# Graph attention on one core: one product tile of four on VectorE, three on ScalarE, and three register reads and one rescale placed elsewhere

## The chip, the cores and the metric

The kernel runs on 1 core of a Trainium2 chip. Its metric is the device time of one execution in microseconds (us); the median of three executions of the kernel before is 3892.24 us.

## The reference

The program is a small graph network: an attention layer over 60000 edges, a mixture of experts, a continuous-filter convolution, and a routed mixture of experts, each added to the node rows `x` (3750 x 256). The change concerns the attention layer alone. Cut to what matters:

```python
feat_all = jnp.einsum('ni,rhid->rnhd', inputs, conv_weights)
feat_src_e = feat_all[edge_type, edge_src]           # gathered rows, 4 heads x 64
e = leaky_relu(el + er, negative_slope=0.2)          # one score per edge and head
m = segment_max(e, edge_dst)
ex = exp(e - m[edge_dst])
denom = segment_sum(ex, edge_dst)
h = segment_sum((ex / denom[edge_dst])[..., None] * feat_src_e, edge_dst)
```

## The kernel before

The edges are sorted by destination into 30 bins of 128 nodes. The stage `attend` goes over 147 groups of K = 4 tiles of 128 edges; all edges of a group fall into one bin, and each group takes a running maximum for its bin, so that sums of earlier groups are scaled down (`keep`) before the new ones are added. The work is written as a software pipeline: at step t, part 0 works on group t, part 1 on group t-1, and so on to part 4 on group t-4. Each engine runs its own in-order program of such steps, `in_steps` unrolls four steps in a hardware loop, and semaphores tie the engines together. The order written by hand in each engine's `step` is thus the order in which the work happens.

In one step the engines do this. GpSimd (POOL) issues four gathers of feature rows into `got` (L811) and one or two scatters of records for a later layer (L816, 1 and 2 in turn); it may fill a `got` slot again when the products of four groups earlier are done. VectorE (DVE) picks the receiver's term (L849, L852), builds the one-hot tile `oh` (L857), adds the gathered score (`z`, L862), forms products for the first `ON_DVE` tiles (L867), adds the old sums (`acc`, L877), reduces the group's maximum over 2048 columns (`tmax`, L884), and from it makes `drop` (L900) and `below` (L905). ScalarE (ACT) turns `below` into exponentials (L926, L928), scales the old sums into `shrunk` (four calls, L934), makes `away` from the one-hot (L940), forms the products of the other tiles (four calls each, L916), copies the transposed one-hot `ohT` (L949), makes `keep` (L957) and copies the transposed scores `eT` (L962). TensorE (PE) transposes `away` into `pT` (L984), sums products into `psum` (L977), multiplies for `er` (L998) and the maximum (L1014), transposes scores (L1006) and spreads all scores of the group into `pmax` with eight matmuls (L1023, L1025).

Two orders matter later. On PE the eight `pmax` matmuls of one step wait for `eT`, and the next step's four transposes into `pT` stand right behind them. On ACT `ohT` waits for those transposes, and what stands between `ohT` and `eT` is one product tile and `keep`, which waits for `drop`.

The bin number of a group is read from memory into a register by `bin_of` (L793) on each engine that addresses `acc`, `mrun` or `er` by bin. `LAST` counts ACT's product calls per group, and PE waits for each tile's four calls before it sums it.

Of the kernel before, what the change touches and what calls it, by code (L numbers as in the profile page):

```python
# [7 lines left out]
ACT = mybir.ActivationFunctionType  # L8
# [25 lines left out]
RELS, HEADS, HD = 8, 4, 64  # L34
# [81 lines left out]
def wait_positive(eng, sem, n):  # L116

    if not isinstance(n, int) or n > 0:
        eng.wait_ge(sem, n)
# [8 lines left out]
def flat(ap, pattern="p a b -> p (a b)"):  # L128
    return ap.rearrange(pattern)
# [598 lines left out]
def attend(nc, c, er, acc, rec1, addr1, table0, table1, feat, bins0):  # L728
# [2 lines left out]

    GROUPS, SLOTS, DEPTH = ET // K, 4, 4
    H1 = HD + 1
    ON_DVE = 2
    LAST = (K - ON_DVE) * HEADS
    ROWS = 2 * K * HEADS
    four = range(SLOTS)
    with Stage(nc, "att") as s:
# [10 lines left out]
        keep = [s.sb(f"keep{u}", [P, HEADS]) for u in four]  # L749
# [9 lines left out]
        shrunk = s.sb("shrunk", [P, HEADS, H1])  # L759
# [14 lines left out]
        me_ready, keep_ready, below_ready, ex_ready = (s.sem(n) for n in ("me_ready", "keep_ready", "below_ready", "ex_ready"))  # L774
# [17 lines left out]
        def bin_of(eng, g):  # L792
            return eng.value_load(bins0[0:1, bass.ds(g, 1)], min_val=0, max_val=NT - 1)  # L793
# [115 lines left out]
        @block.scalar  # L909
        def _(act):  # L910
            def step(t, i, u, parts):
                s1, s2, s3, s4 = ((u - d) % SLOTS for d in (1, 2, 3, 4))

                def products(k):
                    for h in range(HEADS):
                        nc.scalar.activation(f[(u - 3) % 2][:, k, h, 0:HD], got[s3][:, k, h * HD:(h + 1) * HD], ACT.Copy,  # L916
                                             scale=ex[:, k, h:h + 1]).then_inc(last_ready, 1)

                if 4 in parts:
                    bin4 = bin_of(act, t - 4)  # L920
                if 3 in parts:
                    g = t - 3
                    act.wait_ge(below_ready, g + 1)
                    wait_positive(act, f_ready, g)
                    wait_positive(act, last_ready, g * LAST)
                    nc.scalar.activation(ex[:, :, :], below[:, :, :], ACT.Exp).then_inc(ex_ready, 1)  # L926
                    wait_positive(act, sum_ready, g - 1)
                    nc.scalar.activation(f[(u - 3) % 2][:, :, :, HD], below[:, :, :], ACT.Exp).then_inc(col_ready, 1)  # L928
                if 4 in parts:
                    g = t - 4  # L930
                    wait_positive(act, acc_done, g)
                    act.wait_ge(keep_ready, g + 1)
                    for h in range(HEADS):
                        nc.scalar.activation(shrunk[:, h, :], flat(acc[:, bass.ds(bin4, 1), h, :]), ACT.Copy,  # L934
                                             scale=keep[s4][:, h:h + 1]).then_inc(shrunk_ready, 1)
                if 0 in parts:
                    act.wait_ge(oh_ready, t + 1)
                    wait_positive(act, max_ready, t - 3)
                    wait_positive(act, turned, t - 3)
                    nc.scalar.activation(away[u][:, :, :], oh[u][:, :, :], ACT.Identity, bias=c["minus_big"][:, 0:1], scale=BIG).then_inc(away_ready, 1)  # L940
                if 3 in parts:
                    g = t - 3
                    act.wait_ge(ex_ready, g + 1)
                    act.wait_ge(got_s[s3], ((i + 1) if u == 3 else i) * 16 * K)
                    products(ON_DVE)
                if 0 in parts:
                    act.wait_ge(turned, t + 1)
                    wait_positive(act, me_ready, t - 3)
                    nc.scalar.activation(flat(ohT[u][:, :, :]), pT[:, 0:K * P], ACT.Identity, bias=c["ones"][:, 0:1], scale=1.0 / BIG).then_inc(ohT_ready, 1)  # L949
                if 3 in parts:  # L950
                    for k in range(ON_DVE + 1, K):
                        products(k)
                if 2 in parts:
                    g = t - 2
                    act.wait_ge(drop_ready, g + 1)
                    wait_positive(act, shrunk_ready, (g - 3) * HEADS)
                    nc.scalar.activation(keep[s2][:, :], drop[:, :], ACT.Exp).then_inc(keep_ready, 1)  # L957
                if 1 in parts:
                    g = t - 1
                    act.wait_ge(spread_turned, g + 1)  # L960
                    wait_positive(act, max_ready, g - 1)
                    nc.scalar.activation(flat(eT[(u - 1) % 2][:, :, :]), pE[:, 0:HEADS * P], ACT.Copy).then_inc(eT_ready, 1)  # L962

            in_steps(act, step)

        @block.tensor
        def _(pe):
            pe.wait_ge(ready, 12)

            def step(t, i, u, parts):  # L970
                s1, s2, s3 = ((u - d) % SLOTS for d in (1, 2, 3))

                def sums(g, ks):
                    for k in ks:
                        if k >= ON_DVE:
                            pe.wait_ge(last_ready, g * LAST + (k - ON_DVE + 1) * HEADS)
                        ins = nc.tensor.matmul(psum[:, 0:HEADS * H1], oh[s3][:, k, :], flat(f[(u - 3) % 2][:, k, :, :]), start=(k == 0), stop=(k == K - 1))  # L977
                    return ins

                if 0 in parts:  # L980
                    pe.wait_ge(away_ready, t + 1)
                    wait_positive(pe, ohT_ready, t)
                    for k in range(K):
                        ins = nc.tensor.transpose(pT[:, k * P:(k + 1) * P], away[u][:, k, :], c["identb"][:, :])  # L984
                    ins.then_inc(turned, 1)
                    bin0 = bin_of(pe, t)
                if 3 in parts:
                    g = t - 3
                    wait_positive(pe, acc_done, g)
                    pe.wait_ge(col_ready, g + 1)  # L990
                    pe.wait_ge(f_ready, g + 1)
                    sums(g, range(ON_DVE + 1))
                if 0 in parts:
                    pe.wait_ge(ohT_ready, t + 1)
                    wait_positive(pe, picked, t)
                    for k in range(K):
                        for n in range(3):
                            ins = nc.tensor.matmul(per[:, k, 0:RELS * HEADS], ohT[u][:, k, :], flat(erparts[:, n, bass.ds(bin0, 1), :]),  # L998
                                                   start=(n == 0), stop=(n == 2))
                    ins.then_inc(er_ready, 1)  # L1000
                if 1 in parts:
                    g = t - 1
                    pe.wait_ge(e_ready, g + 1)
                    wait_positive(pe, eT_ready, g)
                    for h in range(HEADS):
                        ins = nc.tensor.transpose(pE[:, h * P:(h + 1) * P], spread[s1][:, h, :], c["identb"][:, :])  # L1006
                    ins.then_inc(spread_turned, 1)
                if 2 in parts:
                    g = t - 2
                    pe.wait_ge(m_ready, g + 1)  # L1010
                    wait_positive(pe, below_ready, g)
                    for k in range(K):
                        for n in range(2):
                            ins = nc.tensor.matmul(pme[:, k, 0:HEADS], ohT[s2][:, k, :], mparts[:, n, :], start=(n == 0), stop=(n == 1))  # L1014
                    ins.then_inc(me_ready, 1)
                if 3 in parts:
                    sums(t - 3, range(ON_DVE + 1, K)).then_inc(sum_ready, 1)
                if 1 in parts:
                    g = t - 1
                    pe.wait_ge(eT_ready, g + 1)  # L1020
                    wait_positive(pe, tmax_ready, g)
                    for k in range(K):
                        nc.tensor.matmul(pmax[:, k, :, :], away[s1][:, k, :], bcast(c["identb"][:, :], [[0, HEADS], [1, P]]),  # L1023
                                         start=True, stop=False)
                        ins = nc.tensor.matmul(pmax[:, k, :, :], select[:, k:k + 1].broadcast_to([ROWS, P]), eT[(u - 1) % 2][:, :, :],  # L1025
                                               start=False, stop=True)
                    ins.then_inc(max_ready, 1)

            in_steps(pe, step)

# [1010 lines left out]
```

## Time and profile before

| | us |
|---|---|
| median of 3 executions (3892.16 to 3896.67) | 3892.24 |
| the profiled execution, whole | 3890.25 |
| its span, first to last instruction | 3888.5 |
| attention steps: first to last `tmax` reduction | 729.6 to 1792.2 |
| mean granted TensorE clock over the span | 0.854 |

### The profile page before, as it was taken

Reading aid. Unit: us, or ns where it says so; the run is one execution under the profiler, and the core shown is the slowest. Engines: PE = TensorE matmul, PEld = TensorE weight load, DVE = VectorE, ACT = ScalarE, POOL = GpSimd, SP = SyncE. Lnnn points to the kernel's source line nnn. Section 1 sums busy time; section 2 is a strip of 40 time slices with the busy share of each in tenths; the row PEclk is TensorE's granted clock in tenths of the full one; section 3 lists DMA queues with packets and bytes.
Section 4 is the critical chain, followed back from the end, with each engine's and each line's share of the span. In section 5 each row is a group of like instructions: output and inputs, shape, how many; then the busy total and the mean of one; then the engine's idle time right before and its main releaser. Section 6 shows DMA issues by size and latency. Waiting matters only on the chain. (4 is left out here: it accounts for less than half of the span.)

```text
span 3888.5 us, 66101 instructions
## 1 busy us (share of the span) xinstructions
PE 2800.9 (72%) x16108; PEld 1987.7 (51%) x16109; DVE 2081.9 (54%) x4968; ACT 1366.9 (35%) x3914; POOL 2241.8 (58%) x2248
## 2 busy tenths in 40 slices
PE   5189500588888888884598299999999751699990
PEld 1078400244444444442455078888887330599880
DVE  8421100688888888876433478888888242011112
ACT  0123100476777767763132133333332230122220
POOL 3677777577777777776677566666665004211115
PEclk8599755699999999987699599999999855799995
DMA  4334200233333333362100333223233010444623
GB/s 110 108 111 143 79 2 2 65 76 77 75 77 74 76 75 76 76 74 29 23 10 10 119 85 86 85 85 86 85 86 71 6 41 1 154 150 141 202 77 119
DMA packets 204562, 304.05 MB, mean 78 GB/s; under 512 B 61911, under 2 KB 148223, under 8 KB 203732
## 3 DMA queue, kind: packets, MB, share of 16 engines
q0 software_dynamic: 90784, 168.35, 18.9%
q1 hardware_dynamic: 102772, 125.08, 10.0%
q10 hardware_dynamic: 10944, 9.97, 0.8%
q8 instruction: 18, 0.29, 0.0%
q14 instruction: 44, 0.36, 0.0%
HBM read 235.41 MB, written 67.76 MB: 78 GB/s over the span
## 5 line engine op out<-in xcount | busy, mean ns | idle before, releaser
L811 POOL DMA_INDIRECT att_got<-feat,att_rowidx x588 | 591.3, 1006 | 213.9 <-issue 163.2
L1420 POOL DMA_INDIRECT conv_got<-xtab,conv_rowidx x500 | 483.3, 967 | 295.7 <-DVE conv_msg L1527 164.8
L296 POOL DMA_INDIRECT table<-l0a_rec,l0a_addr x469 | 455.6, 971 | 217.1 <-issue 146.4
L1472 PE MATMUL conv_pf<-conv_wf,conv_act 128*128 128x256 f32 x2000 | 454.4, 380 | 0.0
L1472 PEld LDWEIGHTS conv_pf<-conv_wf,conv_act 128*128 128x128 f32 x2000 | 381.0, 191 | 65.0 <-issue 0.5
L977 PE MATMUL att_psum<-att_f,att_onehot 128*128 128x260 f32 x1176 | 361.7, 434 | 72.0 <-DVE l_acc L877 58.5
L884 DVE TENSOR_REDUCE att_tmax<-att_pmax 128x4 f32<-128x2048 f32 x147 | 336.1, 2287 | 35.4 <-PE att_pmax L1025 35.2
L1438 ACT ACTIVATE conv_act<-conv_p,conv_bf 128x512 f32<-128x512 f32 x250 | 158.2, 684 | 504.2 <-PE conv_p L1464 504.2
L296 POOL DMA_INDIRECT table<-recs_rec,recs_addr x255 | 266.3, 1044 | 117.4 <-issue 77.8
L1916 DVE TENSOR_TENSOR moe_hid<-moe_gatev,moe_p 128x512 f32<-128x512 f32 x76 | 52.3, 688 | 487.9 <-ACT moe_gatev L1896 487.9
L916 ACT ACTIVATE att_f<-att_got,att_ex 128x64 f32<-128x64 f32 x1176 | 308.3, 335 | 0.0
L1868 PE MATMUL moe_p<-moe_xT,moe_w 128*128 128x128 f32 x2432 | 287.8, 277 | 20.2 <-issue 8.9
L1868 PEld LDWEIGHTS moe_p<-moe_xT,moe_w 128*128 128x128 f32 x2432 | 279.1, 193 | 26.4 <-issue 22.9
L1831 POOL DMA_INDIRECT moe_got<-xtab,moe_tokens x76 | 71.8, 945 | 372.1 <-PE moe_pT L1857 362.3
L977 PEld LDWEIGHTS att_psum<-att_f,att_onehot 128*128 128x128 f32 x1176 | 218.9, 206 | 112.4 <-DVE l_acc L877 52.9
L708 PE MATMUL proj_ps<-proj_w,proj_xs 128*128 128x260 f32 x960 | 220.8, 389 | 74.3 <-DVE proj_wr L654 69.7
L984 PE MATMUL att_pT<-all_identb,att_away 128*128 128x128 bf16 x588 | 61.3, 230 | 280.6 <-ACT att_away L940 280.6
L1512 DVE TENSOR_TENSOR l2b_agg<-l2b_agg,conv_psum 128x256 f32 x500 | 210.5, 421 | 96.5 <-issue 81.3
L816 POOL DMA_INDIRECT table<-recs_rec,recs_addr x214 | 224.5, 1049 | 65.2 <-issue 59.7
L1023 PE MATMUL att_pmax<-all_identb,att_away 128*128 128x512 bf16 x588 | 236.9, 403 | 1.1 <-ACT att_eT L962 1.1
L1482 PE MATMUL conv_psum<-conv_msg,conv_onehot 128*128 128x256 f32 x1000 | 236.4, 379 | 0.7 <-DVE l2b_agg L1512 0.7
L708 PEld LDWEIGHTS proj_ps<-proj_w,proj_xs 128*128 128x128 f32 x960 | 181.7, 192 | 104.6 <-DVE proj_wr L654 69.9
(340 smaller groups left out, 4993.3 us busy)
## 6 DMA issues: line engine op xcount, KB each, us to landing
moe_w<-in_L_ffn_w SPq DMA_DIRECT2D x96, 512.0 KB
feat<-proj_out SPq DMA_DIRECT2D x30, 1040.0 KB
results<-moe_y ACTq DMA_DIRECT2D x76, 128.0 KB
att_got<-feat,att_rowidx POOLq DMA_INDIRECT x588
conv_got<-xtab,conv_rowidx POOLq DMA_INDIRECT x500
xtab<-ln_row SPq DMA_DIRECT2D x60, 128.0 KB, 1.7
table<-l0a_rec,l0a_addr POOLq DMA_INDIRECT x469, 2.1
table<-recs_rec,recs_addr POOLq DMA_INDIRECT x469, 2.1
```

Of the source, the lines that this page charges most:

```text
L296: self.nc.gpsimd.indirect_dma_start(out=self.table, out_offset=bass.IndirectOffsetOnAxis(ap=self.addrs[:, j:j + 1], axis=0), in_=self.recs ...
L708: ins = nc.tensor.matmul(ps[r % 7][:, 0:FW], xs[u][:, k, :], w[:, k, r, :], start=(k == 0), stop=(k == 1))
L811: nc.gpsimd.indirect_dma_start(out=got[u][:, k, :], out_offset=None, in_=feat, in_offset=bass.IndirectOffsetOnAxis(ap=rowidx[:, g * K + k: ...
L816: nc.gpsimd.indirect_dma_start(out=table1, out_offset=bass.IndirectOffsetOnAxis(ap=addr1[:, i:i + 1], axis=0), in_=rec1[:, i, :], in_offse ...
L884: v.tensor_reduce(tmax[:, :], pmax[:, :, :, :].rearrange("p k h e -> p h k e"), AX.XY, ALU.max).then_inc(tmax_ready, 1)
L916: nc.scalar.activation(f[(u - 3) % 2][:, k, h, 0:HD], got[s3][:, k, h * HD:(h + 1) * HD], ACT.Copy, scale=ex[:, k, h:h + 1]).then_inc(last ...
L977: ins = nc.tensor.matmul(psum[:, 0:HEADS * H1], oh[s3][:, k, :], flat(f[(u - 3) % 2][:, k, :, :]), start=(k == 0), stop=(k == K - 1))
L1023: nc.tensor.matmul(pmax[:, k, :, :], away[s1][:, k, :], bcast(c["identb"][:, :], [[0, HEADS], [1, P]]), start=True, stop=False)
L1420: nc.gpsimd.indirect_dma_start(out=got[g % 3][:, k, :], out_offset=None, in_=xtab, in_offset=bass.IndirectOffsetOnAxis(ap=rowidx[:, g * K ...
L1472: ins = nc.tensor.matmul(pf[b][:, k, :], act1[s3][:, h, (2 * b + k) * P:(2 * b + k + 1) * P], wf2[:, h, :], start=(h == 0), stop=(h == 1))
L1482: ins = nc.tensor.matmul(bank[:, k * D:(k + 1) * D], oh[s4][:, 2 * b + k, :], msg[s4][:, 2 * b + k, :], start=True, stop=True)
L1868: ins = nc.tensor.matmul(ps[w][:, j * P:(j + 1) * P], wt[w][:, k, j * P:(j + 1) * P], xT[w][:, k, :], start=(k == 0), stop=(k == 1))
```

## The change

`ON_DVE` goes from 2 to 1: VectorE multiplies one tile of each group (four heads of 64 columns instead of eight), and ScalarE three tiles, twelve calls instead of eight. ScalarE rescales the sums of group t-3 behind `ohT` in step t, where it rescaled group t-4 at the head of the step; so the rescale of a group comes earlier, and its wait for the previous group's `acc` moves with it. ScalarE's bin read moves from the head of the step to behind `away`. TensorE's bin read moves from behind the transposes to behind the first sum, and its first run of sums covers two tiles instead of three, the last run two instead of one.

```diff
-    ON_DVE = 2
+    ON_DVE = 1
...
-                if 4 in parts:
-                    bin4 = bin_of(act, t - 4)
...
-                if 4 in parts:
-                    g = t - 4
-                    wait_positive(act, acc_done, g)
-                    act.wait_ge(keep_ready, g + 1)
-                    for h in range(HEADS):
-                        nc.scalar.activation(shrunk[:, h, :], flat(acc[:, bass.ds(bin4, 1), h, :]), ACT.Copy,
-                                             scale=keep[s4][:, h:h + 1]).then_inc(shrunk_ready, 1)
...
                 if 3 in parts:
                     g = t - 3
+                    bin3 = bin_of(act, g)
                     act.wait_ge(ex_ready, g + 1)
...
                 if 3 in parts:
+                    g = t - 3
+                    wait_positive(act, acc_done, g)
+                    act.wait_ge(keep_ready, g + 1)
+                    for h in range(HEADS):
+                        nc.scalar.activation(shrunk[:, h, :], flat(acc[:, bass.ds(bin3, 1), h, :]), ACT.Copy,
+                                             scale=keep[s3][:, h:h + 1]).then_inc(shrunk_ready, 1)
                     for k in range(ON_DVE + 1, K):
                         products(k)
...
-                    bin0 = bin_of(pe, t)
...
-                    sums(g, range(ON_DVE + 1))
+                    sums(g, range(ON_DVE))
+                if 0 in parts:
+                    bin0 = bin_of(pe, t)
+                if 3 in parts:
+                    sums(t - 3, [ON_DVE])
```

ScalarE's program in a steady step before, from `keep` of one step to the products of the next; TENSOR_LOAD and the two ISA rows are the bin read, and the ISA rows ahead of `shrunk` set its address.

```order
L957 ACTIVATE att_keep<-att_drop 128x4
L962 ACTIVATE att_eT<-att_pE 32x512
L793 TENSOR_LOAD all_bins
L793 ISA x2
L926 ACTIVATE att_ex<-att_below 128x16
L928 ACTIVATE att_f<-att_below 128x16
L934 ISA
L934 ACTIVATE att_shrunk<-l_acc,att_keep 128x65
...
L940 ACTIVATE att_away<-att_onehot,all_minus_big 128x512
L916 ACTIVATE att_f<-att_got,att_ex 128x64 x4
L949 ACTIVATE att_onehotT<-att_pT,all_ones 128x512
L916 ACTIVATE att_f<-att_got,att_ex 128x64 x4
```

The same stretch of ScalarE's program in the changed kernel, with its own line numbers (L941 is `ohT`, L947 `shrunk`, L955 `keep`, L960 `eT`).

```order
L960 ACTIVATE att_eT<-att_pE 32x512
L924 ACTIVATE att_ex<-att_below 128x16
L926 ACTIVATE att_f<-att_below 128x16
L931 ACTIVATE att_away<-att_onehot,all_minus_big 128x512
L793 TENSOR_LOAD all_bins
L793 ISA x2
L916 ACTIVATE att_f<-att_got,att_ex 128x64 x4
L941 ACTIVATE att_onehotT<-att_pT,all_ones 128x512
L947 ISA
L947 ACTIVATE att_shrunk<-l_acc,att_keep 128x65
...
L916 ACTIVATE att_f<-att_got,att_ex 128x64 x8
L955 ACTIVATE att_keep<-att_drop 128x4
```

Ahead of `ohT` the four `shrunk` calls are gone and one product tile stays; between `ohT` and `keep` stand now the four `shrunk` calls and two product tiles, where one product tile stood.

TensorE's program before, from the end of `pmax` to the last sum of a group.

```order
L1025 MATMUL att_pmax<-att_eT,att_select 128x512
L984 MATMUL att_pT<-all_identb,att_away 128x128 x4
L793 TENSOR_LOAD all_bins
L793 ISA x2
L977 MATMUL att_psum<-att_f,att_onehot 128x260 x3
L998 ISA
...
L1006 MATMUL att_pE<-all_identb,att_spread 32x128 x4
L1014 MATMUL att_terms<-att_mparts,att_onehotT 128x4 x8
L977 MATMUL att_psum<-att_f,att_onehot 128x260
```

The same stretch of TensorE's program in the changed kernel (L982 is `pT`, L975 the sums).

```order
L1026 MATMUL att_pmax<-att_eT,att_select 128x512
L982 MATMUL att_pT<-all_identb,att_away 128x128 x4
L975 MATMUL att_psum<-att_f,att_onehot 128x260
L793 TENSOR_LOAD all_bins
L793 ISA x2
L975 MATMUL att_psum<-att_f,att_onehot 128x260
L999 ISA
...
L1007 MATMUL att_pE<-all_identb,att_spread 32x128 x4
L1015 MATMUL att_terms<-att_mparts,att_onehotT 128x4 x8
L975 MATMUL att_psum<-att_f,att_onehot 128x260 x2
```

One sum has gone from ahead of the `er` multiplications to the end of the step, and the bin read stands between the two first sums. VectorE's row L867 shrinks from 128x8x64 to 128x4x64 and stays in its place.

## Rows read from the trace of the kernel before

**Rows 1.** The reduction L884: duration least/median/greatest ns, first and last start.

```profile
L884 DVE TENSOR_REDUCE att_tmax<-att_pmax x147: 2276/2285/2293, 729.6 to 1792.2; 128x4 f32<-128x2048 f32 x147
```

**Rows 2.** GpSimd by line, 790 to 1770 us: busy us, mean ns, idle before.

```profile
L811 POOL DMA_INDIRECT att_got<-feat,att_rowidx x539 | 538.7, 999 | 169.1 <-issue 149.4 <-ACT att_f L916 17.5 <-DVE att_f L867 2.1
L816 POOL DMA_INDIRECT table<-recs_rec,recs_addr x201 | 210.9, 1049 | 61.3 <-issue 55.8 <-ACT att_f L916 5.5
```

**Rows 3.** GpSimd in order of time: start us, us, instruction, idle before.

```profile
1367.05 1.45 POOL L811 DMA_INDIRECT att_got<-feat,att_rowidx  x1 [0.30 <-issue]
...
1370.06 0.94 POOL L811 DMA_INDIRECT att_got<-feat,att_rowidx  x1 [0.30 <-issue]
1371.30 1.00 POOL L816 DMA_INDIRECT table<-recs_rec,recs_addr  x1 [0.30 <-issue]
1372.60 0.96 POOL L811 DMA_INDIRECT att_got<-feat,att_rowidx  x1 [0.30 <-issue]
```

**Rows 4.** VectorE's product at 1367 us, in order of time.

```profile
1366.98 0.69 DVE L867 TENSOR_TENSOR att_f<-att_got,att_ex 128x512 f32<-128x512 f32 x1
```

**Rows 5.** Waits, 790 to 1770 us: total us, times, longest.

```profile
ACT att_keep L957 <- DVE att_drop L900: 216.6, 133, 4.7
...
DVE att_z L862 <- DMA att_got<-feat,att_rowidx: 75.9, 57, 3.8
...
PE att_psum L977 <- DVE l_acc L877: 55.2, 50, 3.3
...
ACT att_ex L926 <- issue: 36.3, 133, 0.6
```

**Rows 6.** VectorE in one step, in order of time.

```profile
1368.60 2.29 DVE L884 TENSOR_REDUCE att_tmax<-att_pmax 128x4 f32<-128x2048 f32 x1 [0.40 <-PE att_pmax L1025]
...
1371.51 0.15 DVE L900 TENSOR_TENSOR att_drop<-att_mrun,att_mnew 128x4 f32<-128x4 f32 x1
...
1374.17 0.42 DVE L877 TENSOR_TENSOR l_acc<-att_shrunk,att_psum 128x260 f32 x1
...
1375.10 2.29 DVE L884 TENSOR_REDUCE att_tmax<-att_pmax 128x4 f32<-128x2048 f32 x1 [0.40 <-PE att_pmax L1025]
```

**Rows 7.** ScalarE in the same step, in order of time.

```profile
1371.70 0.20 ACT L957 ACTIVATE att_keep<-att_drop 128x4 f32<-128x4 f32 x1 [1.13 <-DVE att_drop L900]
1371.81 0.57 ACT L962 ACTIVATE att_eT<-att_pE 32x512 bf16<-32x512 bf16 x1
...
1372.76 1.05 ACT L934 ACTIVATE att_shrunk<-l_acc,att_keep 128x65 f32 x4
1373.72 0.71 ACT L940 ACTIVATE att_away<-att_onehot,all_minus_big 128x512 bf16<-128x512 f32 x1
1374.34 1.05 ACT L916 ACTIVATE att_f<-att_got,att_ex 128x64 f32<-128x64 f32 x4
1375.43 0.69 ACT L949 ACTIVATE att_onehotT<-att_pT,all_ones 128x512 bf16<-128x512 bf16 x1
1376.02 1.05 ACT L916 ACTIVATE att_f<-att_got,att_ex 128x64 f32<-128x64 f32 x4
```

**Rows 8.** TensorE in the same step, in order of time.

```profile
1372.44 0.39 PE L1023 MATMUL att_pmax<-all_identb,att_away 128*128 128x512 bf16 x1
...
1375.00 0.40 PE L984 MATMUL att_pT<-all_identb,att_away 128*128 128x128 bf16 x4
```

**Rows 9.** Stretches: us, busy by engine, granted clock, DMA share, GB/s.

```profile
739.00:1801.60 1062.60, 912.62 (x6383) 489.10 (x6382) 860.64 (x2322) 750.93 (x2630) 795.12 (x786) 0.94 0.36 74
...
862.90:866.30 3.40, 1.01 (x7) 0.38 (x6) 1.33 (x5) 2.64 (x10) 2.60 (x3) 1.00 0.53 86
...
1293.00:1296.40 3.40, 2.79 (x12) 0.89 (x12) 3.26 (x9) 3.02 (x12) 2.49 (x4) 1.00 0.17 43
```

**Rows 10.** TensorE in a step at a granted clock of 0.50, in order of time.

```profile
1169.19 0.63 PE L1023 MATMUL att_pmax<-all_identb,att_away 128*128 128x512 bf16 x1
...
1173.51 0.61 PE L984 MATMUL att_pT<-all_identb,att_away 128*128 128x128 bf16 x4
```

## The prediction

> **What bounds the kernel now.** I read the page first, for the stage's share, then GpSimd by line, the waits, and one quiet step on each engine in order of time. The change touches one stage of 147 steps; its first and last maximum reduction are 1062.6 us apart, so a step takes 1062.6 / 146 = 7.28 us [rows 1].
>
> GpSimd sets that pace. In 980 us it is busy for 538.7 + 210.9 us, and idle before its 740 issues for 169.1 + 61.3 = 230.4 us [rows 2]. An idle of 0.30 stands before every issue, also in a quiet stretch [rows 3]; 740 x 0.305 = 225.7 us of the idle is that. So hardly 5 us of real waiting are left, whatever name stands behind the arrow: the queue is full. 980 us hold 134.6 steps of 7.28, so its own pace is (980 - 4.7) / 134.6 = 7.25 us.
>
> The other engines are faster and wait for it: VectorE 75.9 us for gathered rows, ScalarE 216.6 us in `keep` for `drop` [rows 5]. In a quiet step the reductions stand 1375.10 - 1368.60 = 6.50 us apart [rows 6]. There ScalarE idles 1.13 us before `keep` [rows 7].
>
> **What GpSimd gains.** An unhindered gather takes 0.94 and a scatter 1.00 us. The gather at 1367.05 took 1.45; it began 0.07 us after VectorE's product L867, which ran from 1366.98 to 1367.67 [rows 3, 4]. So an issue that begins inside such an operation waits until about 0.12 us before its end: here (1367.05 + 0.51) against 1367.67. All such losses together are (999 - 945) ns x 539 + (1049 - 1000) ns x 201 = 39 us [rows 2]. VectorE has two operations of that length with both inputs in SBUF, the one-hot and L867; half of it, 19 us, is L867's by estimate. With one tile in place of two L867 lasts about 0.35 us by estimate (half its 0.69). The stretch in which an issue is caught falls from 0.57 to 0.23 us, and the mean wait with it, so (0.23 / 0.57)^2 = 0.16 of 19 us stays and 16 us are gained, 0.12 us a step: GpSimd's pace becomes 7.25 - 0.12 = 7.13 us. The bounds of this gain are 0 and 39 us.
>
> On this the Trainium skill (page "SBUF — State Buffer", section "Who interferes with whom") says that an operation with two SBUF inputs contends with GpSimd's reads, and infers that descriptor generation is not stalled by it. The delayed issue speaks against the inference [rows 3, 4]. By the page's inference GpSimd would stay at 7.25 us, and the base of the sum would be 144 x (7.25 - 7.28) = -4 us instead of the figure that follows.
>
> **What ScalarE pays.** There is a chain that closes on itself. From `eT` to the next `pmax` it is 1372.44 - 1371.81 = 0.63 us; `pmax` until the transposes begin, 1375.00 - 1372.44 = 2.56; transposes until `ohT` begins, 1375.43 - 1375.00 = 0.43; `ohT` until the next call, 1376.02 - 1375.43 = 0.59 [rows 7, 8]. That is 4.21 us. Then comes what stands between `ohT` and `keep`. Before, one product tile of four calls; four calls of this kind cost 1373.72 - 1372.76 = 0.96 us from start to start (the `shrunk` group; products have the same spacing, 0.24 each), and from `keep` to `eT` 0.11 more. 4.21 + 0.96 + 0.11 = 5.28, and the 1.22 us missing to 6.50 are the wait for `drop` (1.13, counted from the end of the last call). After, `shrunk` and two product tiles stand there: 4.21 + 3 x 0.96 + 0.11 = **7.20 us**. `drop` is then done long before: it comes 3.06 us behind the start of the reduction [rows 6], thus about 0.63 + 2.66 + 3.06 = 6.35 us behind the start of `eT`, and ScalarE comes to `keep` at 7.09. So this chain takes 1.92 us more, uses up the wait, and binds at 7.20 us a step: slower than GpSimd's 7.13, a little faster than today's 7.28.
>
> Ahead of `ohT` ScalarE loses `shrunk`'s 0.96 us, which is worth nothing: it then waits for `pT` as long. The product call taken from VectorE is worth nothing on VectorE itself, which waits for `pmax` before each reduction.
>
> **Bin reads.** ScalarE's stood ahead of `ex`: 36.3 us of "issue" in 133 steps, 0.27 each [rows 5]. That stall is covered before (the later wait for `drop` is longer) and after (the wait for `pT`). Behind `away` it lies under that call's 0.71 us. TensorE's read lies behind one sum, and a little later TensorE waits for VectorE's score in any case. I take 0 for both; without its cover such a read costs 0.27 us a step, 39 us in 144 steps.
>
> **The new wait.** `shrunk` waits in the same step for the previous group's `acc`; two product tiles, `keep` and `eT` are queued behind it. In the quiet step `acc` starts 1374.17 - 1372.44 = 1.73 us behind the start of `pmax` and takes 0.42 [rows 6, 8]; ScalarE gets to `shrunk` 2.56 + 0.43 + 0.59 = 3.58 us behind it. So 1.4 us to spare. A gather that lands late delays `z`, then `acc`, then the reduction; gathers were waited for up to 3.8 us at a time [rows 5]. Of the 75.9 us in 57 waits, only what exceeds about 1.8 us gets through: VectorE idles 0.40 us before the reduction [rows 6] and gains the 0.70 by which the period grows, and from `drop` to `keep` there are 7.09 - 6.35 = 0.74. I take 3 us for the stage; bounds 0 and 20.
>
> **The clock.** Over the stage the granted clock is 0.94, so about 2 x 0.06 x 1062.6 = 128 us ran at 1.2 GHz [rows 9]. Some falls followed a long idle of TensorE (busy 1.01 of 3.40 us, waiting behind `acc`, 55.2 us of such waits in all), others came while it was busy 2.79 of 3.40 [rows 5, 9]. Before, a slow stretch cost nothing, since GpSimd's queue went on. After, `pmax` lies on the binding chain: at 0.50 it takes 1173.51 - 1169.19 = 4.32 instead of 2.56 us [rows 8, 10], and with the transposes a step is about 2.0 longer, 9.2. If all 128 us stay, that is 128 / 9.2 = 14 steps, 28 us. The falls behind long waits should become rarer, since gathers have more lead than the chain needs; the others should stay, as TensorE idles about as long per step as before. I take two fifths, 11 us; bounds 0 and 56 (twice as many).
>
> **Sum.** 144 steps x (7.20 - 7.28) = -11.5; start and end, +2 (the first group's products end two groups of calls, 1.9 us, later, and GpSimd waits for them; at the end one more group of calls stands before the last sum, so bounds 1 to 3); late gathers +3; clock +11. Together +4.5 us on the profiled execution's 3890.25, that is 3895. The median of the runs shown is 2.0 above it, so I predict **3897 us**. 0.2% (7.8 us) is about what a measurement of this kernel can tell from no change.
>
> **Rivals.** (1) *The chain binds, but nothing falls on it*: the clock holds, since no wait behind `acc` is long any more, and late gathers are absorbed. Then -11.5 + 2 = -9.5, 3883 us. For it: the quiet steps ran at 1.00 and were 6.50 long. Against it: the fall at 1296, without a long wait. It decides in favour of faster if less than 2 us of late gathers and clock remain.
> (2) *The clock falls as often as before, or oftener*: TensorE is busy 912.62 / 146 = 6.25 us a step [rows 9], so it idles some 1 us in each, and now in one place, while ScalarE finishes products. With the 3 us of late gathers, 28 us of clock give 3914 and 56 us 3942. From about 14 us of clock on, it is slower by more than 0.2%. This is the case on the other side.
> (3) *Nothing changes in the pace*: GpSimd gets no relief, stays at 7.25, and the chain hides under it; -4 + 2 + 3, and the clock costs only what exceeds GpSimd's pace, some 5: 3898. It ends where my forecast does, for another reason.
>
> **Numbers.** The forecast with rival 3, within 0.2%: 0.42. Rival 1, faster: 0.18. Rival 2, slower: 0.40, since each small stall that I priced at nothing, 0.05 us a step, adds 7 us. The range for 8 in 10 runs from 3881 (rival 1 with the least at start and end) to 3930 (rival 2 in the middle between its two prices). The forecast's own range is 3886 to 3900.
>
> **What the new profile should show.** ScalarE's wait in `keep` for `drop` nearly gone; instead a wait of about 1 us a step in `ohT` for `pT`. Reductions 7.2 us apart in quiet steps, where 6.5 stood. L867 at about 0.35 us, and gathers nearer to 0.95 in the mean. GpSimd with real waits for ScalarE's products. VectorE's wait for gathers well under 75.9 us. The prediction is wrong if quiet steps stay near 6.5 (the chain isn't closed as I read it), if GpSimd is still without waits, or if the clock's mean in the stage leaves 0.94 far to either side.

## The result, and the profile after

The changed kernel is slower: a median of 3973.93 us (3968.01 to 4004.01, nine executions) against 3892.20 (3888.02 to 3896.67, ten) beside it, a ratio of 1.0223 (95%: 1.0201 to 1.0245). 3897 had been forecast, with a range from 3881 to 3930. The profiled execution of the changed kernel took 3963.04 us, less than any of the nine; the terms below that come from traces are therefore about 10 us short of the medians. Eleven executions are on record: the nine, the profiled one and one of 4011.78 us. On the whole, the longer one took, the lower was its mean granted clock: 3963.04 us at 0.832, 3973.93 at 0.827, 4011.78 at 0.813.

Begin with the first and last maximum reduction, as in [rows 1].

```profile
L884 DVE TENSOR_REDUCE att_tmax<-att_pmax x147: 2278/2291/2293, 732.9 to 1865.3; 128x4 f32<-128x2048 f32 x147
```

The stage lasts 1132.4 us instead of 1062.6. The 69.8 us more are nearly the whole difference of the two profiled executions, 3963.04 - 3890.25 = 72.8. So the question is what happens in these 146 steps.

A quiet step on ScalarE, and the two reductions around it on VectorE, answer to [rows 7] and [rows 6].

```profile
1308.89 0.69 ACT L941 ACTIVATE att_onehotT<-att_pT,all_ones 128x512 bf16<-128x512 bf16 x1 [0.17 <-PE att_pT L982]
1309.48 1.05 ACT L947 ACTIVATE att_shrunk<-l_acc,att_keep 128x65 f32 x4
1310.43 2.00 ACT L916 ACTIVATE att_f<-att_got,att_ex 128x64 f32<-128x64 f32 x8
1312.34 0.19 ACT L955 ACTIVATE att_keep<-att_drop 128x4 f32<-128x4 f32 x1
1312.44 0.57 ACT L960 ACTIVATE att_eT<-att_pE 32x512 bf16<-32x512 bf16 x1
```

```profile
1308.56 2.29 DVE L884 TENSOR_REDUCE att_tmax<-att_pmax 128x4 f32<-128x2048 f32 x1 [0.71 <-PE att_pmax L1026]
...
1315.72 2.29 DVE L884 TENSOR_REDUCE att_tmax<-att_pmax 128x4 f32<-128x2048 f32 x1 [0.27 <-PE att_pmax L1026]
```

The reductions stand 7.16 us apart; most undisturbed steps are 7.16 or 7.17 us long. From `ohT` to `eT` it is 1312.44 - 1308.89 = 3.55 us, and nothing waits on the way: `keep` runs straight behind the products. At a pace of 7.17 us 146 steps would last 146 x 7.17 = 1046.8 us, 15.8 less than before. The loss stands in the other steps. The clock tells where they are (columns as in [rows 9]; the first row is the stage, the next two are its parts up to and from 1583 us, the last four are stretches that follow each other in the second part).

```profile
739.00:1865.00 1126.00, 1015.58 (x6368) 491.03 (x6368) 836.35 (x2313) 888.21 (x3202) 771.13 (x786) 0.87 0.33 70
...
739.00:1583.00 844.00, 750.77 (x4937) 365.31 (x4938) 647.94 (x1793) 685.79 (x2467) 601.61 (x613) 0.92 0.31 73
1583.00:1865.00 282.00, 264.81 (x1434) 125.72 (x1432) 188.41 (x521) 202.41 (x735) 169.53 (x174) 0.70 0.40 62
...
1597.40:1604.10 6.70, 5.76 (x44) 3.04 (x43) 5.72 (x16) 5.68 (x20) 5.13 (x6) 1.00 0.30 81
1604.20:1614.40 10.20, 10.20 (x47) 4.68 (x45) 5.57 (x17) 6.41 (x25) 5.49 (x6) 0.50 0.22 55
1614.50:1621.10 6.60, 5.69 (x43) 2.99 (x43) 5.13 (x15) 5.63 (x20) 5.08 (x6) 1.00 0.32 83
1621.20:1631.40 10.20, 10.20 (x47) 4.68 (x45) 6.20 (x18) 6.52 (x25) 5.42 (x6) 0.50 0.36 55
```

In the stage the clock is 0.87 in the mean, where it was 0.94: about 2 x 0.13 x 1126 = 293 us at 1.2 GHz against 128. Up to 1583 us it is 0.92, and single steps are lengthened. From there on it is 0.70: it falls in every second step, with a period of about 17 us, and steps are about 9.1 and 7.95 us long in turn. TensorE was busy 5.76 of the 6.70 us ahead of one fall and 5.69 of the 6.60 ahead of the next; here are its rows up to the second of these falls.

```profile
1618.09 0.70 PE L999 MATMUL att_terms<-att_erparts,att_onehotT 128*128 x12
1619.40 0.40 PE L1007 MATMUL att_pE<-all_identb,att_spread 128*32 128x128 bf16 x4 [0.62 <-DVE att_spread L888]
1620.09 0.35 PE L1015 MATMUL att_terms<-att_mparts,att_onehotT 128*128 128x4 bf16 x8 [0.29 <-DVE att_mparts L898]
1620.30 1.49 PE L975 MATMUL att_psum<-att_f,att_onehot 128*128 128x260 f32 x4
1621.58 0.63 PE L1024 MATMUL att_pmax<-all_identb,att_away 128*128 128x512 bf16 x1
```

Between the `er` multiplications (L999) and the last sums there are two short idles and two short groups. The two sums at 1620.30, four matmuls, are the last ahead of the fall, and the `pmax` that follows them runs at half speed (0.63 us, where 0.39 is usual [rows 8]).

The waits of the stage, 790 to 1840 us (total, times, longest), answer to [rows 5], and GpSimd's lines to [rows 2].

```profile
ACT att_away L931 <- DVE att_onehot L857: 139.3, 136, 2.2
...
POOL att_got L811 <- ACT att_f L916: 101.3, 47, 3.5
...
DVE att_onehot L857 <- PE att_psum L975: 71.3, 121, 1.3
...
DVE att_z L862 <- DMA att_got<-feat,att_rowidx: 11.6, 13, 1.6
```

```profile
L811 POOL DMA_INDIRECT att_got<-feat,att_rowidx x544 | 532.2, 978 | 257.7 <-issue 156.4 <-ACT att_f L916 101.3
...
L816 POOL DMA_INDIRECT table<-recs_rec,recs_addr x202 | 199.9, 990 | 61.6 <-issue 61.6
...
L867 DVE TENSOR_TENSOR att_f<-att_got,att_ex 128x256 f32<-128x256 f32 x136 | 57.0, 419 | 0.0
```

ScalarE's wait for `drop`, 216.6 us before, is gone. VectorE hardly waits for gathered rows any more (11.6 instead of 75.9), and GpSimd now has real waits for ScalarE's products (101.3, 17.5 before): it no longer sets the pace. Two waits have grown that no step of the prediction named: `away` for the one-hot (139.3 us, 0.8 before) and the one-hot for the last sum (71.3, 1.6 before).

### The profile page after: what moved, and what is told of

It is laid out like the page before. It is cut to its first block and busy times, and to the rows that moved or that the text cites. A ratio compares the mean times of both kernels' runs of the same rounds, so it can differ in the third digit from the quotient of the medians.

```text
span 3961.3 us, 66859 instructions
## 1 busy us (share of the span) xinstructions
PE 2911.3 (73%) x16108; PEld 1994.0 (50%) x16109; DVE 2059.6 (52%) x4968; ACT 1507.4 (38%) x4502; POOL 2221.7 (56%) x2248
## 5 line engine op out<-in xcount | busy, mean ns | idle before, releaser
L811 POOL DMA_INDIRECT att_got<-feat,att_rowidx x588 | 580.0, 986 | 304.1 <-issue 169.3
L916 ACT ACTIVATE att_f<-att_got,att_ex 128x64 f32<-128x64 f32 x1764 | 451.0, 336 | 1.0 <-issue 0.5
L975 PE MATMUL att_psum<-att_f,att_onehot 128*128 128x260 f32 x1176 | 418.8, 474 | 9.0 <-DVE l_acc L877 4.8
L884 DVE TENSOR_REDUCE att_tmax<-att_pmax 128x4 f32<-128x2048 f32 x147 | 336.8, 2291 | 129.6 <-PE att_pmax L1026 129.4
L296 POOL DMA_INDIRECT table<-recs_rec,recs_addr x255 | 266.5, 1045 | 121.9 <-issue 77.6
L982 PE MATMUL att_pT<-all_identb,att_away 128*128 128x128 bf16 x588 | 65.5, 242 | 283.8 <-ACT att_away L931 283.8
L931 ACT ACTIVATE att_away<-att_onehot,all_minus_big 128x512 bf16<-128x512 f32 x147 | 106.1, 721 | 431.5 <-DVE att_onehot L857 431.4
L1024 PE MATMUL att_pmax<-all_identb,att_away 128*128 128x512 bf16 x588 | 260.4, 443 | 1.1 <-ACT att_eT L960 1.1
L975 PEld LDWEIGHTS att_psum<-att_f,att_onehot 128*128 128x128 f32 x1176 | 216.7, 217 | 80.9 <-ACT att_f L916 44.1
L1026 PE MATMUL att_pmax<-att_eT,att_select 32*128 32x512 bf16 x588 | 255.5, 435 | 0.0
L816 POOL DMA_INDIRECT table<-recs_rec,recs_addr x214 | 211.8, 990 | 65.2 <-issue 65.2
```

Source lines behind the costliest of these rows:

```text
L296: self.nc.gpsimd.indirect_dma_start(out=self.table, out_offset=bass.IndirectOffsetOnAxis(ap=self.addrs[:, j:j + 1], axis=0), in_=self.recs ...
L811: nc.gpsimd.indirect_dma_start(out=got[u][:, k, :], out_offset=None, in_=feat, in_offset=bass.IndirectOffsetOnAxis(ap=rowidx[:, g * K + k: ...
L816: nc.gpsimd.indirect_dma_start(out=table1, out_offset=bass.IndirectOffsetOnAxis(ap=addr1[:, i:i + 1], axis=0), in_=rec1[:, i, :], in_offse ...
L884: v.tensor_reduce(tmax[:, :], pmax[:, :, :, :].rearrange("p k h e -> p h k e"), AX.XY, ALU.max).then_inc(tmax_ready, 1)
```

## The experiments

**The theory: the clock.** As predicted, `pmax` lies on the chain that now sets the step. A fall lengthens the step, and TensorE's thin stretch then comes round again in a form that brings the next fall. The rivals: the step is long for another reason, above all for gathers that land late; or the moved bin read of TensorE does the harm; or one half of the change does it alone. Each time below stands against the kernel before on the same chip.

**Five dead multiplications.** The changed kernel, with five matmuls of 256 columns behind the `er` multiplications, into a half of a PSUM bank that nobody reads. They change nothing but TensorE's activity.

```diff
                 ins.then_inc(er_ready, 1)
+                for _ in range(5):
+                    nc.tensor.matmul(pT[:, K * P:2 * K * P].bitcast(F32).rearrange("p (k n) -> p k n", k=2), c["identb"][:, :],
+                                     bcast(c["identb"][:, :], [[0, 2], [1, P]]), start=True, stop=True)
```

> The changed kernel with five more matmuls of 256 columns on TensorE in each step, right behind the er multiplications, into an unused half of the pT bank; their results are read by nobody. Theory A (the chain over ScalarE and TensorE sets 7.17 us a step, as predicted, and the whole loss is TensorE's clock, which falls because TensorE has little to do between the er multiplications and the last sums): the granted clock of the stage goes from 0.87 to 0.97 or more, the reductions stand 7.17 us apart throughout, the stage shrinks by about 85 us against the changed kernel's profile, total 3880, that is 0.3% faster than the kernel before. Rival B (the loss is ScalarE's longer work, or GpSimd waiting for later products, and the clock only goes along): no gain, 3963 to 4010. Rival C (TensorE's bin read between two sums is the cause): no gain either.

Measured: 3897.82 us (3895.99 to 3901.05), ratio 1.0030 (1.0019 to 1.0041). The stage, three groups of TensorE's order and VectorE's wait for gathered rows (790 to 1790 us):

```profile
L884 DVE TENSOR_REDUCE att_tmax<-att_pmax x147: 2283/2292/2293, 730.8 to 1801.5; 128x4 f32<-128x2048 f32 x147
```

```profile
739.00:1801.00 1062.00, 997.38 (x7086) 505.24 (x7085) 836.62 (x2313) 891.40 (x3199) 775.27 (x786) 0.98 0.35 74
```

```profile
935.66 0.45 PE L999 MATMUL att_terms<-att_erparts,att_onehotT 128*128 x12
935.96 0.70 PE L1003 MATMUL att_pT<-all_identb 128*128 128x256 bf16 x5
936.66 0.40 PE L1010 MATMUL att_pE<-all_identb,att_spread 128*32 128x128 bf16 x4
```

```profile
DVE att_z L862 <- DMA att_got<-feat,att_rowidx: 23.1, 25, 1.6
```

The granted clock is back at 0.98, and with it 3973.9 - 3897.8 = 76 us between the medians, 1132.4 - 1070.7 = 62 us between the profiled stages. The quiet step stayed at 7.17 us. Only TensorE's activity was altered, so the clock costs most of what the change lost. Late gathers are not its cause: VectorE waited longer for them here (23.1 us against 11.6), and the stage was shorter. It is still 1070.7 - 1046.8 = 24 us longer than 146 quiet steps: the ends, the falls that remain, and steps in which a gather lands late. For that reason the time is a miss against the 3880 that I expected.

**Two dead multiplications**, `range(2)` in the same loop.

> The changed kernel with two of the extra matmuls a step instead of five. Theory A (TensorE's thin stretch lets the clock fall, and falls lie on the chain): between the changed kernel and the one with five: fewer than 33 falls, 3900 to 3945. Rival (the extra matmuls help through something else than what they add to TensorE's work, their mere presence between the two operations): the same as with five, 3898.

```profile
739.00:1805.00 1066.00, 958.82 (x6657) 464.63 (x6656) 836.91 (x2313) 891.55 (x3201) 776.07 (x786) 0.98 0.35 74
```

3901.37 us (3893.69 to 3906.10), ratio 1.0031 (1.0020 to 1.0043), at the same granted clock. Two do what five do, at the low end of what the theory allowed and close to the rival's 3898. So this run does not tell whether the matmuls help by their amount or by their place between the two operations; the same amount elsewhere in the step was not tried.

**The same five in the kernel before.** This tells whether the slow clock was worth anything there.

> The kernel before with the same five matmuls in each step. Theory A: the clock rises to 0.97 or more and the time stays where it is, 3885 to 3893, since GpSimd sets the pace and falls cost nothing there. Rival (a fall costs as much wherever it happens): 120 us at 1.2 GHz were worth about 26 us, 3862.

```profile
739.00:1788.00 1049.00, 963.08 (x7085) 529.76 (x7084) 857.73 (x2313) 747.32 (x2607) 793.46 (x786) 0.96 0.36 75
```

3885.54 us (3878.98 to 3890.40), ratio 0.9996 (0.9987 to 1.0005). About 2 x 0.04 x 1049 = 84 us stay at 1.2 GHz instead of 128, short of what I expected, and the time is the same. At the changed kernel's price, 62 us for some 250 us less at 1.2 GHz, the 44 us would have been worth 11; the interval is -5 to +2. That agrees with the prediction's sentence that a slow stretch cost nothing before, because GpSimd's queue went on, unless the matmuls cost as much as the clock gave. The 23 executions of the kernel before that stand beside this run agree too: in them time doesn't follow the clock (3882.13 us at 0.850, 3890.75 at 0.855).

**The products alone.** The kernel before with `ON_DVE = 1` and no move.

```diff
-    ON_DVE = 2
+    ON_DVE = 1
```

> Only the split of the products: one tile on VectorE, three on ScalarE, rescale and bin reads where they stood before. Theory A: the chain through ohT holds two product tiles, 4.21 + 2 x 0.96 + 0.11 = 6.24 us, and stays under the 6.50 of the reduction's chain; GpSimd goes on to set the pace, relieved of half of its collisions with VectorE's product, 7.13 instead of 7.25 us: 3876 to 3880, ratio 0.996, the clock in the stage 0.93 to 0.95. Rival B (the extra product tile on ScalarE is what costs): slower than 3950.

3870.99 us (3861.83 to 3883.71), ratio 0.9959 (0.9944 to 0.9973): 0.4% faster, at a clock of 0.97 in the stage. GpSimd by line, 790 to 1740 us, and TensorE ahead of a `pmax`:

```profile
L811 POOL DMA_INDIRECT att_got<-feat,att_rowidx x533 | 515.9, 968 | 178.0 <-issue 161.7 <-ACT att_f L916 15.4 <-DVE att_f L867 0.9
L816 POOL DMA_INDIRECT table<-recs_rec,recs_addr x199 | 196.9, 990 | 60.7 <-issue 59.1 <-ACT att_f L916 1.5
```

```profile
1238.28 0.35 PE L1014 MATMUL att_terms<-att_mparts,att_onehotT 128*128 128x4 bf16 x8
1238.50 1.12 PE L977 MATMUL att_psum<-att_f,att_onehot 128*128 128x260 f32 x4
1239.46 0.38 PE L1023 MATMUL att_pmax<-all_identb,att_away 128*128 128x512 bf16 x1
```

A gather takes 968 ns in the mean and a scatter 990, where it was 999 and 1049. GpSimd's pace by these rows is 4 x (0.968 + 0.305) + 1.5 x (0.990 + 0.305) = 7.03 us, a little better than the 7.13 forecast. On VectorE the quiet step grew from 6.50 to 6.9: two sums, 1239.46 - 1238.50 = 0.96 us, now stand ahead of `pmax`, one before. GpSimd's pace of 7.03 hides that. The clock is not free here, though: among the seven executions time goes with it (3861.83 us at 0.863, 3883.71 at 0.855).

**The products with the five dead multiplications.**

> The products alone, with the same five matmuls of 256 columns behind the er multiplications as in the first experiment. Theory A: six falls of the clock, 55 us at 1.2 GHz, go away, but GpSimd sets the pace there, so little is won: 3862 to 3872. Were the clock worth as much as in the changed kernel, in which 33 falls cost some 60 us, it would be 3858 or less.

3867.00 us (3860.59 to 3869.46), ratio 0.9944 (0.9932 to 0.9956), at a clock of 0.99 in the stage: the fastest version of all, though its interval overlaps that of the products alone.

**The moves alone**, the changed kernel with `ON_DVE = 2`.

> Only the moves: the rescale and ScalarE's bin read behind ohT and away, TensorE's bin read behind the first sum, with two product tiles on VectorE as before. Theory A: the chain holds shrunk and one product tile, 6.24 us, under 6.50; GpSimd sets the pace as before: 3892, within 0.2%. Rival C (one of the moves is what costs): most of the 80 us stays, 3950 or more.

```profile
739.00:1802.00 1063.00, 915.76 (x6360) 485.97 (x6358) 855.04 (x2313) 773.82 (x2615) 799.18 (x786) 0.93 0.35 74
```

3894.77 us (3890.74 to 3905.23), ratio 1.0023 (1.0011 to 1.0036), at a clock of 0.93. So neither half of the change brings the loss by itself: -0.4% and +0.2% make +2.2% together. Only with both do `shrunk` and two product tiles stand behind `ohT`.

**TensorE's bin read back behind the transposes**, the rest as changed.

```diff
+                    bin0 = bin_of(pe, t)
...
-                    sums(g, range(ON_DVE))
-                if 0 in parts:
-                    bin0 = bin_of(pe, t)
-                if 3 in parts:
-                    sums(t - 3, [ON_DVE])
+                    sums(g, range(ON_DVE + 1))
```

> The changed kernel with TensorE's bin read alone back where it stood, behind the four transposes. Theory A: nothing changes, quiet steps of 7.17 us and the clock at about 0.87, 3963 to 4010. Rival C: the read between the two sums was what let TensorE idle, the clock goes back to 0.94 and the time below 3900.

```profile
739.00:1872.00 1133.00, 1018.24 (x6361) 502.63 (x6360) 835.04 (x2314) 887.40 (x3198) 771.16 (x786) 0.85 0.33 70
```

3962.74 us (3930.77 to 3969.63), ratio 1.0171 (1.0137 to 1.0205); the clock is as low, 0.85. The medians lie 11 us apart, and the two intervals (the changed kernel's is 1.0201 to 1.0245) overlap. So the read's place is at most a small part of the loss.

**One product tile moved back ahead of `ohT`**, the rest as changed.

```diff
                     products(ON_DVE)
+                    products(ON_DVE + 1)
...
-                    for k in range(ON_DVE + 1, K):
+                    for k in range(ON_DVE + 2, K):
```

> The changed kernel with one product tile moved on ScalarE: two of its three stand ahead of ohT (in the time in which ScalarE waits for the transposes) and one behind it, where one and two stood; every operation of the change is kept. Theory A: the chain through ohT holds shrunk and one tile, 4.21 + 0.96 + 0.96 + 0.11 = 6.24 us, so it lies under the other chains; the reductions stand 6.88 us apart in quiet steps as with the products alone (there two sums stand between the multiplication for the maximum and pmax), GpSimd sets the pace, and falls of the clock are mostly absorbed: 3866 to 3880, ratio 0.995 to 0.998. Rival B (the amount of work on ScalarE, not its place): 3950 or more.

```profile
739.00:1812.00 1073.00, 953.12 (x6359) 481.33 (x6357) 830.74 (x2313) 876.73 (x3195) 769.65 (x786) 0.93 0.35 74
```

3909.80 us (3898.59 to 3917.27), ratio 1.0053 (1.0036 to 1.0070). With a shorter chain (quiet steps of 6.88 to 7.0 us) 3973.9 - 3909.8 = 64 us came back; as the clock rose too, from 0.87 to 0.93, the two are not separated here. It stays 39 us above the products alone, where I expected it to end: a miss in size. ScalarE still waits for the one-hot, 1.15 us a step:

```profile
ACT att_away L931 <- DVE att_onehot L857: 155.8, 135, 2.2
```

**That order with the five dead multiplications.**

> The changed kernel with two product tiles ahead of ohT and one behind, and five of the extra matmuls a step. Without them it had 14 falls, 167 us at 1.2 GHz, and 3910 us. Theory A: what it lost against the products alone (3871) is the clock again: falls shrink to a few, 3865 to 3880. Rival (the rescale behind ohT costs by itself, since ScalarE then waits 1.15 us a step for the one-hot with nothing to do): it stays at 3900 or more though the clock is at 0.97.

3900.16 us (3898.75 to 3903.66), ratio 1.0032 (1.0020 to 1.0043), 20 us above what I expected, and what the rival forecast. The clock came back to 0.98 in the stage, but quiet steps grew from about 6.9 to between 7.14 and 7.28 us, so the run does not decide between the two. A likely reason, not tested, is that with two product tiles ahead of it `ohT` is later, and the dead multiplications then stand on the chain.

**The third tile's sum earlier.** The products alone, with one of the two last sums moved behind the `er` multiplications, to bring the 6.9 us step back to 6.5.

```diff
+                if 3 in parts:
+                    sums(t - 3, [ON_DVE + 1])
...
-                    sums(t - 3, range(ON_DVE + 1, K)).then_inc(sum_ready, 1)
+                    sums(t - 3, range(ON_DVE + 2, K)).then_inc(sum_ready, 1)
```

> The products alone (one tile on VectorE, three on ScalarE, rescale and bin reads as before), and on TensorE the third tile's sum moved from the end of the step to behind the er multiplications, where TensorE idles 0.6 us waiting for VectorE's score. Theory A: the chain through the reduction goes from 6.88 back to 6.50 us, so GpSimd alone sets the pace (4 x 1.27 + 1.5 x 1.29 = 7.03 us with the durations measured with the products alone) and has more in hand after a fall of the clock: 3855 to 3866, ratio 0.991 to 0.994; the clock in the stage 0.95 or more. Rival: GpSimd was the bound already, and no more is to be had: 3871.

```profile
L811 POOL DMA_INDIRECT att_got<-feat,att_rowidx x527 | 511.7, 971 | 172.5 <-issue 157.5 <-ACT att_f L916 14.3 <-DVE att_f L867 0.6
L816 POOL DMA_INDIRECT table<-recs_rec,recs_addr x198 | 206.5, 1043 | 60.4 <-issue 59.4 <-ACT att_f L916 0.9
```

3881.67 us (3877.18 to 3890.06), ratio 0.9988 (0.9980 to 0.9997): a miss, 11 us slower than the products alone. The quiet step did come back to 6.50 us and gave nothing, since GpSimd sets the pace, and the scatters went from 990 back to 1043 ns, 198 x 0.053 = 10.5 us. That is the size of the loss, and the trace shows where it arises:

```profile
845.80 0.69 DVE L857 TENSOR_TENSOR att_onehot<-all_ramp,att_recs 128x512 f32<-128x512 f32 x1
...
845.97 1.39 POOL L816 DMA_INDIRECT table<-recs_rec,recs_addr  x1 [0.30 <-issue]
```

This scatter began inside VectorE's one-hot. Of the 207 scatters between 780 and 1780 us, 34 began there more than 0.1 us before its end and took 1.30 us in the mean; the others took 0.99. In the products alone none of 207 did, and none took over 1.15 us. So the order of the steps on the two engines decides whether scatters meet the one-hot; that their delay makes the whole loss is argued from its size.

## Why the prediction was wrong, by its own steps

**The step that failed is the clock's.** It took 11 us with bounds of 0 and 56, because "the others should stay, as TensorE idles about as long per step as before". They did not stay. The clock cost 76 us between medians, 62 between profiled stages, above the upper bound. The price was nearly right: 293 us at 1.2 GHz are 293 / 9.2 = 32 steps of the prediction's kind, which at 2.0 us each make 64 (with the dead multiplications some 40 us of the 293 stay). What failed is how often the clock falls, and the share of two fifths. The premise was a mean over all steps, 1.03 us of idle in each. Here is one undisturbed step of the kernel before, of the changed kernel and of the products alone (columns as in [rows 9]):

```profile
1042.63:1049.14 6.51, 5.81 (x46) 3.17 (x46) 5.76 (x17) 4.89 (x18) 4.85 (x5) 1.00 0.25 65
...
1028.46:1035.62 7.16, 6.18 (x46) 3.13 (x46) 5.75 (x16) 6.08 (x23) 5.25 (x6) 1.00 0.31 81
...
1603.97:1610.87 6.90, 5.84 (x46) 3.24 (x46) 5.68 (x17) 6.44 (x24) 5.30 (x6) 1.00 0.33 84
```

In such a step TensorE idled 0.70 us before and 0.98 after. But it idled 1.06 in the products alone, at a clock of 0.97 in the stage, so idle time by itself does not give the number of falls in any of these kernels. What the bound left out, I think, is that falls can bring on the next once `pmax` lies on the binding chain: a step with a fall is about 2 us longer, and from about 1583 us on every second step is one. That repetition is in the rows; its cause is argued, not tested. The prediction's own sign of being wrong, a clock that leaves 0.94 far, came true with 0.87.

The Trainium skill (page "TensorE: Matmul & The Clock Gate", section "HAM oscillation — how this bites in real kernels") describes a kernel that loses its clock once in each pass of a loop and ties it to waits for transfers. The trace agrees on the repetition. It differs on what stands ahead of a fall: the two idles of TensorE shown there are 0.62 and 0.29 us, and neither is for a transfer.

**The term for late gathers may have been too small.** I took 3 us, and 2 for the ends. The 24 us that stay with the dead multiplications hold both, and the few falls left; how much is the gathers' was not separated. The new wait of `shrunk` for `acc` was as small as forecast, 1.2 us in all. The spare time that should swallow a late gather was computed to `drop`; the one-hot that waits for the last sum, and `away` behind it, were not in it.

**The chain was right.** 7.20 us were forecast, 7.17 measured, and the pieces agree: `ohT` to `eT` 3.58 by the sum and 3.55 in the rows. The base of the sum, -11.5 us for 144 steps, stands in the trace as 1046.8 - 1062.6 = -15.8. The measured terms close by their construction: -15.8, +24 and +62 make the +70 of the stage.

**GpSimd's relief was right in kind and too small in size**, in the products alone 0.22 us a step (7.25 to 7.03) where 0.12 was forecast, though L867 lasts 0.42 and not 0.35 us. The sum over L867 came out: 61 gathers between 780 and 1780 us began inside it before (counted like the scatters above), at 1.23 us in the mean, and 18 in the products alone, at 1.09, where others take 0.95; that is 16.8 us less 2.4, some 14 of the 16 forecast. What the prediction left as it was is the one-hot's half: 46 of 207 scatters began inside it before, at 1.27 us, and none in the products alone, another 12.6 us. That half was luck, as the third tile's sum brought it back. The Trainium skill (page "SBUF — State Buffer", section "Who interferes with whom") infers that descriptor generation is not stalled by an operation with two SBUF inputs; here gathers and scatters that begin inside one last longer, so the trace disagrees again.

**The bin reads are no part of the loss that shows**: put back, TensorE's changed the time by 11 us between medians with overlapping intervals, and the moves alone by 0.2%, so the 0 taken for both is borne out only to that. The waits went where they should: `drop` gone, `z` shorter, GpSimd behind ScalarE's products. The forecast wait of 1 us a step in `ohT` for `pT` mostly stands elsewhere, in `away` for the one-hot (139.3 us in 136 steps).

**Rival 2 names what happened**: the clock falls oftener. Its price stopped at 3942. Its place holds in part: the two idles do lie in the stretch in which ScalarE makes its products, but what TensorE waits for there is VectorE, its score and its maximum.

**What stays open.** Why the clock holds at one order and falls at another of nearly the same activity; why falls look free in the kernel before and not in the products alone, both at GpSimd's pace; where the 39 us of the order with one tile moved back go; and why gathers land late in some steps, which was not tried.

## What to carry to other kernels

Before a chain through TensorE is made the binding one, look at what the granted clock does in that stage: falls that cost little under another engine's pace can be paid in full afterwards, and can repeat. Bound such a term by a fall in every second step, as seen here, and not by the falls counted before. Two dead multiplications in TensorE's thinnest stretch are a cheap way to test it, and can be a remedy if they are off the chain. And whether an issue on GpSimd meets a long two-input operation on VectorE depends on how the two programs lie to each other: count how many meet it before and after.

## What the runs showed of the hardware

In the stretch ahead of a fall TensorE was busy 5.76 of 6.70 us by the profile, with no wait above 0.62 us in the rows shown, and the falls came back in every second step. Adding 0.70 us of matmuls a step that compute nothing made one kernel 76 us faster, and another not at all. A scatter that began inside VectorE's one-hot took 1.30 us in the mean instead of 0.99; such meetings came with quiet steps of 6.50 us (34 of 207 scatters) and not with steps of 6.9 to 7.05 (none of 207), with the same operations on both engines.
